# Two accumulators instead of four in the scatter pass of a graph network kernel

### Which function is being tuned?

```python
msg  = gelu(bn(node_repr[dst]) @ W1 + b1)           # a row for each node, sent along each edge
sums = segment_sum(msg, src, num_segments=12500)    # here the sum runs over the unsorted end
cnt  = segment_sum(ones, src, num_segments=12500)
agg  = sums / maximum(cnt, 1.0)[:, None]
out  = gelu(bn(concat([node_repr, agg])) @ W2 + b2)
x    = layernorm(x + out)
```

### What does the change do?

The number of accumulators goes from four to two everywhere: tile t goes to accumulator t mod 2, the setup stage and the first stage clear one accumulator each instead of two, and the node layer loads two parts for each window and adds them in one operation instead of two.

```diff
-NACCS = 4
+NACCS = 2
...
-        per_update = {"L0": 3, "L1": 1, "L2b": 3, "L3": 5}[kind]
+        per_update = {"L0": 2, "L1": 1, "L2b": 3, "L3": 5}[kind]
...
                         all_ = parts[:, k % 2, :, :, :].rearrange("p k w f -> p k (w f)")
-                        ch.link(nc.vector.tensor_tensor(all_[:, 0:2, :], all_[:, 0:2, :], all_[:, 2:4, :], ALU.add))
                         ch.link(nc.vector.tensor_tensor(all_[:, 0, :], all_[:, 0, :], all_[:, 1, :], ALU.add))
```

### What does the profiler show before the change?

One profiled execution on the slowest core, in us unless ns is written; L12 is line 12 of the kernel. 1 busy time (PEld: TensorE's weight loads), 2 busy tenths in 40 slices (PEclk: granted clock), 3 DMA queues, 4 the chain that ended last, 5 costly groups with the idle time before them and its releaser, 6 DMA issues. The chain is left out here.

```text
span 12826.5 us, 133823 instructions
## 1 busy us (share of the span) xinstructions
PE 5379.1 (42%) x30532; PEld 4276.7 (33%) x30532; DVE 4496.4 (35%) x14208; ACT 2971.9 (23%) x5419; POOL 9146.6 (71%) x8648
## 2 busy tenths in 40 slices
PE   0233333333379999974322332322222323333333
PEld 0233233322255555543222222322222323323332
DVE  4233333333365555543111111211111333333334
ACT  4111111111255444432111110111111112222223
POOL 3588888888637777766777776777777657777773
PEclk6666666666689999986666666666666556666665
DMA  4455555555654444443333334333333433333333
GB/s 150 99 71 70 72 72 72 70 72 72 106 150 133 133 133 133 133 130 108 101 104 104 104 101 113 98 104 104 102 103 104 130 67 115 112 114 115 112 115 79
DMA packets 1282147, 1339.69 MB, mean 104 GB/s; under 512 B 407323, under 2 KB 1113665, under 8 KB 1231888
## 3 DMA queue, kind: packets, MB, share of 16 engines
q0 software_dynamic: 452864, 579.24, 23.7%
q1 hardware_dynamic: 681952, 690.23, 16.7%
q10 hardware_dynamic: 147248, 69.27, 2.2%
HBM read 711.82 MB, written 626.20 MB: 104 GB/s over the span
## 5 line engine op out<-in xcount | busy, mean ns | idle before, releaser
L1232 POOL DMA_INDIRECT E_got<-table,idx_buf x3136 | 2978.1, 950 | 1069.1 <-issue 972.9
L1483 POOL DMA_INDIRECT acc<-to_add,idx_buf x1568 | 2438.0, 1555 | 499.7 <-issue 251.2
L1260 PE MATMUL ps<-E_got,E_onehot 128*128 128x128 f32 x6272 | 1169.5, 372 | 2843.7 <-DMA E_got<-table,idx_buf 2843.7
L1260 PEld LDWEIGHTS ps<-E_got,E_onehot 128*128 128x128 f32 x6272 | 1133.2, 284 | 2880.2 <-issue 2880.2
L1675 POOL DMA_INDIRECT m_got<-table,idx x1568 | 1480.6, 944 | 735.9 <-issue 475.8
L2004 POOL DMA_INDIRECT a_got<-table,idx_buf x1568 | 1482.0, 945 | 578.2 <-issue 510.7
L1273 ACT ACTIVATE E_sums<-ps 128x512 f32<-128x512 f32 x784 | 468.1, 597 | 3552.5 <-PE ps L1260 3552.5
L1242 DVE COPY idx_buf<-src_T 128x16 int32 x196 | 40.8, 208 | 3218.1 <-PE ps L1260 3210.2
L1418 PE MATMUL ps<-same,s_onehot 128*128 128x128 bf16 x1568 | 224.3, 293 | 1373.4 <-ACT counts L1447 1373.4
L2089 PE MATMUL ps<-a_msg,a_onehot 128*128 128x136 f32 x3136 | 625.5, 375 | 353.6 <-DVE a_msg L2054 305.9
L1447 ACT ACTIVATE counts<-ps 128x512 f32<-128x512 f32 x392 | 233.8, 596 | 2268.8 <-DMA acc<-to_add,idx_buf 2066.5
(11 more groups left out here) (377 smaller groups left out, 10417.3 us busy)
## 6 DMA issues: line engine op xcount, KB each, us to landing
runs<-E_sums SPq DMA_DIRECT2D x196, 1024.0 KB
runs<-a_sums SPq DMA_DIRECT2D x98, 1088.0 KB
runs<-m_sums SPq DMA_DIRECT2D x98, 1024.0 KB
rows_in<-by_run ACTq DMA_DIRECT2D x800, 64.0 KB
rows_in<-by_run SPq DMA_DIRECT2D x784, 64.0 KB
E_got<-table,idx_buf POOLq DMA_INDIRECT x3136
ea<-edge_attr SPq DMA_DIRECT2D x97, 512.0 KB
L_parts<-acc SPq DMA_DIRECT2D x56, 462.0 KB
```

The source lines that it names most:

```text
L1232: nc.gpsimd.indirect_dma_start(got[:, s, t, :], None, tab_in, bass.IndirectOffsetOnAxis(ap=idx_buf[:, s, t:t + 1], axis=0)).then_inc(gathe ...
L1260: ins = nc.tensor.matmul(b[:, (t % 4) * F:(t % 4 + 1) * F], onehot[:, s, t, :], got[:, s, t, :], start=True, stop=True)
L1483: nc.gpsimd.indirect_dma_start(acc[k], bass.IndirectOffsetOnAxis(ap=idx_buf[:, s, t:t + 1], axis=0), to_add[:, s, t, :], None, compute_op= ...
```

### How long did it take before?

| | |
|---|---|
| profiled execution: time, span | 12,828.25 us, 12,826.5 us |
| GpSimd busy | 9,146.6 us (71%) |
| VectorE, ScalarE, TensorE matmul busy | 4,496.4, 2,971.9, 5,379.1 us |
| scatter pass, first to last scatter | 528.0 to 3,442.3 us |
| GpSimd busy in 528 to 3,445 us | 2,438.0 us |
| DMA share, traffic in 528 to 3,445 us | 0.55, 71 GB/s |
| traffic in 1,500 to 1,700 us, in 40 slices | between 29 and 156 GB/s |
| node layer L0, first to last sum of parts | 3,459.0 to 3,641.6 us |
| DMA share, traffic in 3,445 to 3,700 us | 0.72, 188 GB/s |

### Did it help?

Run time went up by 2.8%.

The changed kernel takes 13,184.34 us (median of four, 13,181.15 to 13,187.34), 358 us more than before: ratio 1.0279, 95% interval 1.0262 to 1.0297, slower. 13,136 us had been forecast, with a range of 12,780 to 13,450.

A forecast was written before the change was run, and what follows sets the result against it. GpSimd was taken to bound the scatter pass, VectorE nearly the longest engine in the node layer. From 12,826 us: plus 235 for waits, plus 130 for bursts, less 45 and 10, about 13,136 us; range 12,780 to 13,450.

The forecast's parts named there:

- That GpSimd sets the pace of the scatter pass, and that a scatter lands about 3.4 us after its start: Scatter pass: GpSimd issues one of 1,568 scatters every 1.86 us; a scatter lands 3.42 us after its start.
- GpSimd's restart after a real wait: Scatter pass with two accumulators: restart between 0.30 and 0.89 us after a landing; middle taken, 0.15 us times 1,568, 235 us.
- Bursts of loads of message rows delay landings: Scatter pass: scatters land later during bursts of window loads; 0.25 us more for a third of them, 130 us.
- The strongest way to the other side: Scatter pass: scatters land just in time, GpSimd keeps 1.86 us; kernel about 12,775 us; faster by over 0.2%: chance 0.18.
- Node layer, 45 us gained: Node layer: VectorE's first sum goes, 29 us, and half of its 28.6 us load wait; 45 us gained together.
- Clears, 10 us gained: Two earlier stages: one accumulator clear less in each gives perhaps 10 us.

### Why was the prediction right in direction and near in size, and which terms missed?

The main cause of the slowdown is the distance of GpSimd's wait. A scatter that must wait for another can start only 4.11 us after that one's start (the median where each waited for the one right ahead); GpSimd alone issues one every 1.86 us. With four accumulators the wait looks back over four scatters (7.44 us) and costs nothing; with two it looks back over two (3.72 us), so every pair takes at least about 4.11 us. Putting only that wait at two back, in the kernel with four accumulators, lengthened the pass from 2,914 to 3,317 us and the kernel by 400 us (ratio 1.0311).

**That GpSimd sets the pace of the scatter pass, and that a scatter lands about 3.4 us after its start: right.** The forecast took 3.42 us from one place: from the start of a half's sixteenth and last scatter to VectorE's copy that waits for its landing. Over all halves that distance is 3.45 us in the median before and 3.44 after. The landing hasn't changed; only now GpSimd, which sets the pace, waits for it. The Trainium skill, in "DMA: Bandwidth & Descriptors", section "Anatomy of one DMA — SWDGE (gpsimd) path", puts a DMA issued from GpSimd at about 2.0 us fixed plus its bytes at 436 GB/s, and lays most of the fixed part to the receipt of the write. By that rule 128 rows of 528 bytes give an estimate of 2.16 us; the trace has 3.45 less the 1.555 us of GpSimd's own instruction, 1.90 us, if the rule is counted from that instruction's end. So counted, it agrees roughly; no run here splits the 1.90 us.

**GpSimd's restart after a real wait: the term that was mis-sized.** The forecast had read two values, 0.30 us (its gap when it never waits) and 0.89 us (its start after the end of a ScalarE activation in the stage that makes the message rows), and took the middle: 0.15 us more a scatter, 235 us. With one scatter open at a time the runs gave 4.11 us from start to start, so 0.67 us behind the 3.44 us: nearer the upper value. The changed kernel's trace shows it directly: where VectorE's copy and a scatter wait for the same landing, the scatter starts 0.675 us after the copy in the median of 96 halves. So two scatters take 4.11 us and not 3.72, 0.195 us more each, 306 us in all. With the loads of the message rows cut to one row in 128 the pass was 342 us longer than before the change. Nearly all of the 36 us between lies in 69 of the 1,566 distances from a scatter to the next but one, those over 4.6 us, and about half of it at the second and third scatter of a half; what delays those was not tried.

**Bursts of loads of message rows delay landings: right in kind, half the size.** The forecast was 0.25 us for a third of the scatters, 130 us. With the loads cut to one row of 128 the pass fell from 3,318.6 to 3,256.1 us: 62 us. That the forecast for the whole pass, 365 us, came within 39 us of the measured 404 is in part luck: 107 us too little for the waits between scatters met 68 us too much for the bursts.

**The strongest way to the other side, that a scatter lands just in time and nothing is lost: wrong.** It needed a restart within 0.30 us. That gap was read where the next wait was already satisfied. With four accumulators and a wait for the scatter three ahead, where 5.58 us are to hand against 4.11, nothing was lost (12,822.37 against 12,822.35 us). The time given for this way, 12,775 us, also lay below the low end of the stated range, and its own terms (12,826 less 45 and 10) give 12,771.

**Node layer, 45 us gained: mis-sized, 14 measured.** The forecast had two parts. Half of VectorE's 28.6 us of waiting for the loaded parts was to go, 14 us. It fell to 17.0 us, 11.6 less:

```profile
L1085 DVE TENSOR_TENSOR L_parts<-L_parts 128x924 f32<-128x924 f32 x14 | 15.7, 1122 | 17.0 <-DMA L_parts<-acc 17.0
```

These waits lie in the first three windows, and of the 14 us gained 8.3 lie between the first and the fifth sum of parts. The step that failed is the other part: that VectorE's removed sum (14 times 2.08 us, 29 us) would shorten the stage because VectorE was nearly its busiest engine. The instructions that wait for `L_res`, idle time in us and count, show where VectorE's time went; before:

```profile
DVE L_res L1140: 22.4, 14
```

and after:

```profile
DVE L_res L1139: 42.3, 14
```

VectorE is idle 20 us longer ahead of that addition, which needs the result of a ScalarE activation. The starts of the sum of parts say the same. After the change, from the fifth window to the last, they come every 12.90 us to the hundredth (3,878.35 to 3,994.45 us for nine windows), and VectorE is busy in 72.3 of these 116.1 us, ScalarE in 87.6. Before, they came every 13.35 us on the mean (3,506.01 to 3,639.47 for ten). That a loop through ScalarE and TensorE, from which nothing had been removed, sets the 12.90 us is read from the trace; no run took anything out of it.

**Clears, 10 us gained: mis-sized, 38 measured.** The setup stage and the stage that makes the message rows each fill one accumulator with zeros less, and the forecast gave these no cost but a small one. In fact ScalarE, which issues the fills of the message stage, was held in issuing them (79 us before, 43 after) while the first message rows waited for its activation. Filling a second, unused tensor again moved the first scatter from 490.2 back to 527.5 us. The Trainium skill says in "DMA: Bandwidth & Descriptors", section "Issuing engines are not separate DMA queues", that the time to initiate a DMA on a sequencer is usually small beside the DMA. This trace doesn't agree for such fills: after the change the issues of two fills took 43.5 us (280.84 to 324.35), while ScalarE's queue moved their 10.1 MB until about 342 us.

The measured pieces are 404.4 - 37.8 - 13.7 = 352.9 us; 6.2 us of the longer span lie behind this layer, within what other kernels with the same code there scatter. The forecast's own were 365 - 45 - 10 = 310. The difference is 39 us too little for the pass, those 6 us, and 3 us too much gain elsewhere. The last is small only by luck, because 31 us too much for the node layer met 28 us too little for the clears.

### What carries over to other kernels?

When the number of buffers that chain their writes is cut, compare two times: the latency from the start of one write to the start of the next that waits for it, landing and the issuing engine's restart both in it, and the number of buffers times the issue period. Here it was 4.11 against 2 × 1.86 and 3 × 1.86 us: three was free, two cost 400 us. A gap measured where the engine never waits (0.30 us here) is no measure of its restart after a wait (0.67 us). And work taken off a busy engine need not shorten a stage: here 29 us less for VectorE came back for the most part as 20 us more of waiting.

### What did the runs show of the hardware?

- GpSimd, when it really waits for a landing, starts the next scatter about 0.67 us after VectorE starts on such a landing (4.11 less 3.44 us); its gap between scatters without a wait is 0.30 us. The number of open scatters hardly matters for the landing: VectorE starts 3.45 us after the scatter's start with four open and 3.44 with two or with one, and from start to start it is 4.11 us with one open as with two and no bursts.
- Large fills issued from ScalarE held it: one `dma_start` of 3.4 MB of zeros behind one of 6.7 MB took 42.86 us of issue; with two of 6.7 MB ahead of it, the issues took 0.61, 45.89 and 32.84 us.
- Where GpSimd waited for a landing, the trace names "issue" as the releaser in most cases (616.2 of 903.5 us), though changing the distance of the wait alone brought those gaps (two back) and took them away (three back).
